# Graph layer with batch norm and layer norm: each half of a row block gets its own list of 64 extra edges, with high and low parts stacked in the partitions

**Profiler page.** The page is one execution under the profiler, slowest core; times in us unless marked ns, Lnnn a source line. Parts: engine busy times, 40 slices in busy tenths (PEclk is TensorE's granted clock), DMA queues, the critical chain, the costliest instruction groups (busy, mean ns, idle before and its releaser), DMA issues. The chain is left out here.

```text
span 2497.9 us, 29809 instructions
## 1 busy us (share of the span) xinstructions
PE 1733.5 (69%) x9412; PEld 1409.4 (56%) x9412; DVE 1957.2 (78%) x3473; ACT 1471.2 (59%) x2848; POOL 1405.9 (56%) x688
## 2 busy tenths in 40 slices
PE   7999999999999999999999999998300000000000
PEld 5788888888888888888888778886100000000000
DVE  7846888888888888888888788887787777666665
ACT  4343555455555554555455545553499998788786
POOL 6034555555656555655646555556496566566564
PEclk9999999999999999999999999999655555555555
DMA  5567888888887888888888888888999999999997
GB/s 191 163 214 226 259 269 257 280 243 273 274 277 240 272 276 255 263 268 265 269 258 253 267 272 262 256 263 252 382 402 426 426 426 426 425 426 421 409 420 311
DMA packets 125248, 750.28 MB, mean 300 GB/s; under 512 B 20778, under 2 KB 20778, under 8 KB 65695
## 3 DMA queue, kind: packets, MB, share of 16 engines
q1 hardware_dynamic: 71422, 615.82, 65.7%
q0 software_dynamic: 53664, 132.51, 20.8%
HBM read 512.70 MB, written 246.22 MB: 304 GB/s over the span
## 5 line engine op out<-in xcount | busy, mean ns | idle before, releaser
L585 PE MATMUL pd<-wc_hi,x_hi 128*128 128x512 f32 x1564 | 625.4, 400 | 18.0 <-DVE wc_lo L1000 15.2
L812 ACT ACTIVATE h_out<-pd 128x512 f32<-128x512 f32 x391 | 233.8, 598 | 653.0 <-PE pd L587 652.9
L587 PE MATMUL pd<-wc_hi,x_lo 128*128 128x512 f32 x1564 | 612.4, 392 | 0.0
L586 PE MATMUL pd<-wc_lo,x_hi 128*128 128x512 f32 x1564 | 610.4, 390 | 0.0
L1478 POOL DMA_INDIRECT h_scratch<-zz,si x156 | 320.3, 2053 | 422.9 <-DVE xe_lo L1160 196.5
L1503 POOL TENSOR_TENSOR hx<-hx,scale_b 128x2560 f32<-128x2560 f32 (+2 forms) x73 | 339.3, 4662 | 203.9 <-DMA hx<-h_scratch 203.9
L585 PEld LDWEIGHTS pd<-wc_hi,x_hi 128*128 128x128 f32 x1564 | 294.1, 188 | 76.8 <-issue 16.2
L587 PEld LDWEIGHTS pd<-wc_hi,x_lo 128*128 128x128 f32 x1564 | 293.7, 188 | 63.8
L586 PEld LDWEIGHTS pd<-wc_lo,x_hi 128*128 128x128 f32 x1564 | 294.6, 188 | 57.7
L1428 POOL DMA_INDIRECT xn<-x,gi x156 | 292.1, 1873 | 47.7 <-issue 44.9
L960 ACT ACTIVATE hx<-hx,nr,rs 128x512 f32<-128x512 f32 x295 | 214.4, 802 | 74.7 <-DVE nr L1351 74.7
(11 more groups left out here) (252 smaller groups left out, 3494.7 us busy)
## 6 DMA issues: line engine op xcount, KB each, us to landing
raw<-xT_whole SPq DMA_DIRECT2D x78, 1280.0 KB, 7.8
h_scratch<-h_out SPq DMA_DIRECT2D x78, 1280.0 KB, 11.2
hx<-x SPq DMA_DIRECT2D x78, 1280.0 KB, 20.6
hs<-h_scratch SPq DMA_DIRECT2D x76, 1280.0 KB, 8.0
hx<-h_scratch SPq DMA_DIRECT2D x59, 1280.0 KB, 15.4
out<-hx SPq DMA_DIRECT2D x59, 1280.0 KB, 18.1
h_out<-h_scratch SPq DMA_DIRECT2D x18, 1280.0 KB, 15.4
out<-h_out SPq DMA_DIRECT2D x18, 1280.0 KB, 18.1
```

The source lines that it names most:

```text
L585: pe.matmul(pd[i][0:n, :], hi, wc["hi"][:, kc, :], start=kc == 0, stop=False)
L586: pe.matmul(pd[i][0:n, :], hi, wc["lo"][:, kc, :], start=False, stop=False)
L587: last = pe.matmul(pd[i][0:n, :], lo, wc["hi"][:, kc, :], start=False, stop=kc == KC - 1)
L812: act.activation(h_out[0:n, b, t, :], pd[(b + t) % 2][0:n, :], ACT.Copy).then_inc(s_ev, 1)
```

**Old kernel.**

- time, median of 3 runs: 2498.21 us (2496.45 to 2499.74)
- span of the profiled execution: 2497.9 us
- TensorE (PE) busy: 1733.5 us, 69% of the span
- VectorE (DVE) busy: 1957.2 us, 78%
- ScalarE (ACT) busy: 1471.2 us, 59%
- GpSimd (POOL) busy: 1405.9 us, 56%
- moved to and from HBM: 304 GB/s over the span

**Task.**

```python
def layer(x, src, dst, W_l, b_l, W_r, gamma, beta):          # x is 50000 x 512, float32
    summed = segment_sum(x[src], dst, 50000)                  # 25000 random edges and one loop per row,
    cnt = segment_sum(ones, dst, 50000)                       # sorted by dst: 75000 edges
    aggr = summed / maximum(cnt, 1.0)[:, None]
    h = aggr @ W_l.T + b_l + x @ W_r.T
    mu, var = mean(h, axis=0), mean((h - mean(h, axis=0))**2, axis=0)
    return relu((h - mu) * rsqrt(var + 1e-5) * gamma + beta)

out = layernorm(x + layer(x, src, dst, ...), axis=-1)
```

**Change tried.** An extra now belongs to one half: the setup ranks the extras of either half by themselves, and the list has places 0 to 63 for half 0 and 64 to 127 for half 1 (before, one list of 128 for the pair). For each half a tile `xs[:, h]` holds in its 128 partitions the high parts of the 64 rows and, in the other 64 partitions, their low parts. The rows of `spread` are laid twice, below one another, to match, and one product per half, over 128 partitions, sums both parts. `extras_high` and `extras_low` have one instruction for each half, and `spread` is built by four instructions of 64 x 128 in the place of one of 128 x 256.

```diff
+XL = P // 2
-        b2 = {n: s0(f"b2_{n}", [P, WIN, U], BF16) for n in ("slot", "member", "sofar")}
+        b2 = {n: s0(f"b2_{n}", [P, WIN, U], BF16) for n in ("slot", "member0", "member1", "sofar0", "sofar1")}
-        xe_hi = sr("xe_hi", [P, D], F32R)
-        xe_lo = sr("xe_lo", [P, D], F32R)
+        xs = sr("xs", [P, 2, D], F32R)
+        def list_of(h):
+            return slice(h * XL, (h + 1) * XL)
             def rank_extras():
                 pe.wait_ge(s_member, 1)
-                for j in range(2):
-                    pe.matmul(banks[1][j][0:EB, 0:HALF], tri[0:EB, 0:EB], half(b2["member"], j), start=True, stop=False)
-                    last = pe.matmul(banks[1][j][0:EB, 0:HALF], ones_b[0:EB, 0:EB], half(b2["sofar"], j),
-                                     start=False, stop=True)
+                for h in range(2):
+                    for j in range(2):
+                        pe.matmul(banks[1 + h][j][0:EB, 0:HALF], tri[0:EB, 0:EB], half(b2[f"member{h}"], j),
+                                  start=True, stop=False)
+                        last = pe.matmul(banks[1 + h][j][0:EB, 0:HALF], ones_b[0:EB, 0:EB], half(b2[f"sofar{h}"], j),
+                                         start=False, stop=True)
             def spread_extras(u, h):
+                pe.wait_ge(s_xel, 2 * u + h + 1)
                 if h == 0:
-                    pe.wait_ge(s_xel, u + 1)
                     pe.wait_ge(s_spread, u + 1)
                 if u > 0:
                     pe.wait_ge(s_d, 2 * u + h - 1)
-                to = spread[:, h * P:(h + 1) * P]
-                pe.matmul(spread_to[h][:], to, xe_hi[:], start=True, stop=False)
-                pe.matmul(spread_to[h][:], to, xe_lo[:], start=False, stop=True).then_inc(s_e, 1)
+                pe.matmul(spread_to[h][:], spread[:, h * P:(h + 1) * P], xs[:, h, :], start=True, stop=True).then_inc(s_e, 1)
             def extras_high(u):
...
-                act.activation(xe_hi[:], xe[:], ACT.Copy).then_inc(s_xeh, 1)
+                for h in range(2):
+                    act.activation(xs[list_of(h), h, :], xe[list_of(h), :], ACT.Copy).then_inc(s_xeh, 1)
...
-            link(dve.tensor_tensor(va, va, vb, ALU.add))
-            link(dve.scalar_tensor_tensor(b2["member"][a], code, 1.0, va, ALU.is_equal, ALU.mult))
+            dve.scalar_tensor_tensor(b2["member0"][a], code, 1.0, va, ALU.is_equal, ALU.mult)
+            link(dve.scalar_tensor_tensor(b2["member1"][a], code, 1.0, vb, ALU.is_equal, ALU.mult))
             for w in range(1, WIN):
-                link(dve.tensor_tensor(b2["sofar"][a, w], b2["sofar"][a, w - 1], b2["member"][a, w - 1], ALU.add))
+                dve.tensor_tensor(b2["sofar0"][a, w], b2["sofar0"][a, w - 1], b2["member0"][a, w - 1], ALU.add)
+                link(dve.tensor_tensor(b2["sofar1"][a, w], b2["sofar1"][a, w - 1], b2["member1"][a, w - 1], ALU.add))
...
             for j in range(2):
                 lot = slice(j * WIN // 2, (j + 1) * WIN // 2)
-                last = dve.scalar_tensor_tensor(vb[:, lot].rearrange("p w u -> p (w u)"), banks[1][j][a, 0:HALF], 1.0,
-                                                b2["member"][a, lot].rearrange("p w u -> p (w u)"), ALU.add, ALU.mult)
+                for h, v in enumerate((vb, vc)):
+                    last = dve.scalar_tensor_tensor(v[:, lot].rearrange("p w u -> p (w u)"), banks[1 + h][j][a, 0:HALF],
+                                                    1.0 + h * XL, b2[f"member{h}"][a, lot].rearrange("p w u -> p (w u)"),
+                                                    ALU.add, ALU.mult)
             link(last)
-            dve.tensor_copy(xr[a].rearrange("p u w -> p w u"), vb)
-            link(dve.tensor_reduce(cov[a, 1:2], vb, AX.XY, ALU.max))
+            dve.tensor_tensor(xr[a].rearrange("p u w -> p w u"), vb, vc, ALU.add)
+            link(dve.scalar_tensor_tensor(va, vb, float(XL), vc, ALU.add, ALU.max))
+            link(dve.tensor_reduce(cov[a, 1:2], va, AX.XY, ALU.max))
             def extras_low(u):
-                dve.wait_ge(s_xeh, u + 1)
-                dve.tensor_tensor(xe_lo[:], xe[:], xe_hi[:].bitcast(F32), ALU.subtract).then_inc(s_xel, 1)
                 if u > 0:
                     dve.wait_ge(s_e, 2 * u)
-                dve.tensor_scalar(spread[:], iota1_f[:], ct[:, u % 4, 17:18], None, ALU.is_equal).then_inc(s_spread, 1)
+                for h in range(2):
+                    dve.wait_ge(s_xeh, 2 * u + h + 1)
+                    dve.tensor_tensor(xs[list_of(1 - h), h, :], xe[list_of(h), :], xs[list_of(h), h, :].bitcast(F32),
+                                      ALU.subtract).then_inc(s_xel, 1)
+                for h in range(2):
+                    cols = slice(h * P, (h + 1) * P)
+                    for to in range(2):
+                        last = dve.tensor_scalar(spread[list_of(to), cols], iota1_f[list_of(h), cols],
+                                                 ct[list_of(h), u % 4, 17:18], None, ALU.is_equal)
+                last.then_inc(s_spread, 1)
...
-                            pool.wait_ge(s_xel, u)
+                            pool.wait_ge(s_xel, 2 * u)
```

More of the change, by code:

```diff
@@ L993, in _ @@
             dve.memset(valsx[:, :, :, 3:4], 0.0)
-            dve.memset(b2["sofar"][:, 0:1, :], 0.0)
+            for h in range(2):
+                dve.memset(b2[f"sofar{h}"][:, 0:1, :], 0.0)
             dve.wait_ge(s_wl_in, 16)
```

**Forecast.** The prediction took TensorE to bound the kernel where the change acts. From 2498 us it took 35 us for removed spread matmuls and added 6 us of waits and 1 us of setup: 2470 us, range 2460 to 2492 us.

**Effect.** The edit cost 0.87% of the run time.

The changed kernel took 2523.05 us (median of 4 runs, 2516.34 to 2527.85), against 2498.57 us before (median of 4 runs). The ratio is 1.0087, with a 95% interval of 1.0071 to 1.0103: 24 us slower, where 28 us faster was forecast.

A forecast was written before the change was run, and what follows sets the result against it.

The forecast's parts named there:

- TensorE set the pace of the loop before: Main loop: TensorE busy for 249.4 and 247.1 of 250 us, VectorE with 209 to 211 us of work.
- 35 us for it: Main loop: two of four spread matmuls fewer per turn, 2 x 0.226 = 0.45 us, over 78 turns.
- some 1.6 us of that idle time remain, so TensorE should still set the pace: Each turn: of VectorE's about 3 us idle, some 1.6 us stay after the shorter turn and added work.
- allowance of 6 us of waits: Main loop: TensorE waits more often for the extras in turns whose gathered rows come late; 6 us in all.
- The size of the added work: VectorE, each turn: about 1.1 us more, some 0.65 us for low parts and 0.4 us for spread.
- The path to a slower kernel that the prediction gave: VectorE's idle time is unusable, so 1.1 us reaches TensorE every turn: 51 us more, 2549 us; chance of slower 0.07.
- The setup, of which 1 us was allowed: Setup: about 3 us more VectorE work beside TensorE's first products, of which 1 us shows.

**Why the prediction was wrong.**

The change made the kernel 24 us slower, where 28 us faster was forecast. The main cause is VectorE's work. To spread both parts with one product, each half's low parts need an instruction of their own and spread has to be built in four pieces; these cuts alone, in the kernel with one product for each half, raised the time from 2473.0 to 2512.9 us, and in the kernel before, with both its products, from 2498.8 to 2543.8 us. The two products that the change removes give back 26 to 31 us. What the cuts cost is more.

- That TensorE set the pace of the loop before, and that a removed product is worth its start-to-start distance of 0.226 us, was right. Turns without a wait went from 18.9 to 18.4 us with four plain tiles and from 21.6 to 21.2 us with five. But the forecast took 35 us for it, and with one of the two spread products of each half left out and nothing else changed the time fell by 26 us. TensorE's idle time in the loop rose there from 13.7 to 17.2 us, and its time at half clock hardly (4.0 us, 3.4 us before), so a part of the missing 9 us isn't accounted for.
- The step that failed is "some 1.6 us of that idle time remain, so TensorE should still set the pace", with its allowance of 6 us of waits. It set VectorE's idle time per turn, a mean of 3 us, against the added work. The mean was not far off: VectorE is still idle for 2.2 us per turn in the changed loop ((1590.5 - 1422.7) / 77). But TensorE waits for it all the same: its wait for the extras grew from 9.6 to 36.5 us. The idle time is not where the added work needs it. Of VectorE's 223 us of idle time between 300 and 1700 us, about half, 117 us, lay before dT_hi, where it waits for TensorE and ScalarE in a fixed order; in the changed kernel 69 us still lie there. In one turn of the changed kernel it stood 1.75 us there and then came 2.2 us late with the spread. And the mean hides two kinds of turns: VectorE had 17.4 us of work in the usual turn, against 18.9 us of TensorE's in the short turns, so at most 1.5 us were free there and not 3. With the change it has 19.1 us of work in such a turn, against 18.4 us of TensorE's. That slack does not explain the size of the loss by itself: with VectorE's cuts alone and both products kept, 19.1 us of work stand against 18.9 us, and the loss was as large (45 us). Why is open.
- The size of the added work was a mis-sized term: 1.66 us per turn measured, where 1.1 us was estimated. The low parts came out as said (0.69 us); the four pieces of spread take 299 ns each, about 0.8 us more than the one instruction of 395 ns, by durations, where 0.4 us was allowed; and the remainder, under 0.2 us, is overlap that is lost: the one low part and the one spread began some 0.07 us before the instruction ahead of them ended, and the new ones don't. The size alone was not the failure: with one product for each half and spread alone cut in four, 0.8 us of added work per turn, the time was already 11 us above that with one product alone, where 6 us of waits were allowed for 1.1 us.
- The cost of a wait was counted once, as its length. After one wait of 2.2 us TensorE was granted half clock for a stretch, 10 matmuls in the time of 18, and eight of the 16 waits of over 1 us between 300 and 1700 us were followed by half clock. The loop of the changed kernel has 34 us at half clock, so about 15 us more are lost than before ((34 - 3.4) / 2); this share is worked out from the clock's record and was not isolated by a run.
- The path to a slower kernel that the prediction gave, the added work reaching TensorE because VectorE's idle time can't be used, is the one that came, but not in every turn. Its 2549 us were too high for the change: 19 of the 77 turns end in such a wait, and those inside the loop all end a turn of four plain tiles.
- ScalarE's second instruction was not in the forecast at all. With it added to VectorE's cuts the ratio rose from 1.0059 to 1.0084, which the intervals don't separate. The setup, of which 1 us was allowed, can't be told apart: the loop started at 177.0 us instead of 173.2 us in the profiled runs, but kernels with the setup of before started it anywhere from 173.3 to 178.6 us, and the kernel with all three cuts and the setup of before was as slow as the change.

Moving VectorE's instructions for the extras 2.8 us earlier in its order took TensorE's wait away from the spread and put it before the plain products and the transposes; at 2536.6 us it was slower still. So putting the extras earlier in VectorE's order did not bring the gain back; since VectorE then stood longer before ScalarE's high parts (90 us, against 22.5 us), the run doesn't show what an earlier hand-over alone is worth.

**What to carry to other kernels.**

An engine that is busy for 83% of a loop is not one with 17% to spare: where two engines meet in every turn, set the added work against the slack of the shortest turn, at the point where it is handed over, not against the mean. Even that slack is an upper bound, as fixed waits lie inside the turn: with one product for each half, VectorE had 17.5 us of work beside TensorE's shortest turn of 18.4 us, and 0.8 us more already cost 11 us. Halving the partitions of an instruction saved none of its time here (686 against 685 ns), so a layout that splits VectorE's work by partitions to save a matmul has to be priced in whole instructions: 4 x 299 ns and 2 x 686 ns in the place of 395 and 685 ns, to save 2 x 226 ns of TensorE. Count a TensorE wait together with the half clock that may follow it.

**What was not expected of the hardware.**

- A wait of 2.18 us in a loop that had otherwise kept TensorE busy was followed by a granted clock of 0.50, with 10 matmul starts in 3.40 us where the next 3.40 us have 18. A wait of 2.27 us that ended at 461.9 us was not: the granted clock stayed at 1.00.
- VectorE read 64 partitions and wrote the other 64 at no extra time per instruction: 686 ns for the low parts in the changed kernel, which move from one half of the partitions to the other, 684 ns where the same size stayed in place, in the kernel with one product for each half and VectorE's instructions cut.
